# Attention scores in three double PSUM banks, projection units in one

**Trace summary.** How to read it: one execution, slowest core, us unless ns; L and a number is a source line. 1 busy time by engine, 2 the same in 40 slices (tenths; PEclk the granted TensorE clock), 3 DMA queues, 4 the chain that set the end, 5 groups by cost and what they waited for, 6 DMA issues and landing times.

```text
span 1055.2 us, 16791 instructions; the slowest of 8 cores (1047.0 to 1055.2 us)
## 1 busy us (share of the span) xinstructions
PE 990.8 (94%) x5972; PEld 444.9 (42%) x6034; DVE 555.8 (53%) x1064; ACT 548.1 (52%) x846; POOL 191.6 (18%) x191
## 2 busy tenths in 40 slices
PE   3999998899999999999989699999999999999998
PEld 1444444454334444334434244444444444444443
DVE  5568979767556656556579740021130433744523
ACT  2245363356889999888984353333333354331321
POOL 2021414310010002000112128670000000123020
PEclk9899999999999999999999899999999999999999
DMA  8982469463344017243364999952400026032222
GB/s 161 212 230 45 116 130 184 81 149 62 65 83 95 19 34 135 56 79 66 124 215 66 146 152 154 211 100 54 81 1 1 1 40 120 7 114 80 41 80 80
DMA packets 102689, 102.10 MB, mean 97 GB/s; under 512 B 69200, under 2 KB 83152, under 8 KB 101328
## 3 DMA queue, kind: packets, MB, share of 16 engines
q0 software_dynamic: 21216, 54.74, 27.6%
q1 hardware_dynamic: 81392, 46.27, 19.1%
HBM read 91.75 MB, written 16.78 MB: 103 GB/s over the span
## 4 chain that ended last, share of the span: by engine, by line
PE 70%; DVE 17%; issue 5%; ACT 3%; DMA 3%; SPq 2%; DVEq 0%; ACTq 0%
PE db L1633 10%; PE db L1599 10%; PE ub L963 8%; PE sd L1153 7%; PE db L371 7%; PE ct L1198 6%; PE db L397 6%; PE db L385 5%; PE ub L973 4%; DVE st L436 3%; PE db L1612 3%; PE ub L1016 2%; PE db L1586 1%; DVE st L1731 1%; DVE S L1728 1%
## 5 line engine op out<-in xcount | busy, mean ns | idle before, releaser
L1166 ACT ACTIVATE AT<-sd 128x512 bf16<-128x512 f32 (+3 forms) x384 | 170.8, 522 | 7.0 <-PE sd L1153 6.9
L1683 ACT ACTIVATE HM<-db,csts 128x512 bf16<-128x512 f32 x128 | 80.7, 684 | 139.0 <-PE db L1599 139.0
L1172 ACT ACTIVATE AT<-sd 128x1024 bf16<-128x1024 f32 (+1 forms) x128 | 125.8, 983 | 35.0 <-PE sd L1153 33.1
L1633 PE MATMUL db<-HM,f2U 128*128 128x512 bf16 x500 | 119.2, 379 | 2.6 <-ACT HM L1683 2.0
L1599 PE MATMUL db<-P,f1V 128*128 128x512 bf16 x504 | 119.8, 379 | 0.5
L1153 PE MATMUL sd<-QK 48*128 48x512 bf16 (+3 forms) x640 | 92.5, 351 | 4.5 <-ACT AT L1172 2.3
L1198 PE MATMUL ct<-AT,VA 128*64 128x512 bf16 (+3 forms) x640 | 88.6, 353 | 7.5 <-DVE AT L1180 5.9
L1779 DVE CAST P<-db 128x1024 bf16<-128x1024 f32 x4 | 4.9, 1225 | 137.9 <-PE db L1633 137.9
L1633 PEld LDWEIGHTS db<-HM,f2U 128*128 128x128 bf16 x512 | 49.9, 98 | 62.9 <-issue 3.7
L1599 PEld LDWEIGHTS db<-P,f1V 128*128 128x128 bf16 x512 | 49.9, 98 | 61.0 <-issue 1.2
L371 PE MATMUL db<-XKa,wk 128*128 128x512 bf16 x250 | 58.3, 392 | 5.4 <-DVE XKa L486 4.9
(11 more groups left out here) (174 smaller groups left out, 1398.2 us busy)
## 6 DMA issues: line engine op xcount, KB each, us to landing
S<-xs POOLq DMA_DIRECT2D x32, 512.0 KB, 12.0
x_out<-S SPq DMA_DIRECT2D x15, 512.0 KB, 2.7
xs<-X SPq DMA_DIRECT2D x3, 2048.0 KB, 10.9
QK<-QS SPq DMA_DIRECT2D x48, 96.0 KB, 2.5
wr<-wrT POOLq DMA_DIRECT2D x4, 1024.0 KB, 18.1
wv<-wvT POOLq DMA_DIRECT2D x4, 1024.0 KB, 26.5
X<-x_in SPq DMA_DIRECT2D x2, 2048.0 KB, 13.4
f1V<-fc1V POOLq DMA_DIRECT2D x16, 256.0 KB, 9.9
```

The costliest lines, as they stand in the source:

```text
L1166: m = act.activation(AT[q % 4][:, TB * s + off:TB * (s + 1)], SD[:, b0 + off:b0 + TB], AF.Exp, scale=0.125).then_inc(a_exp, 1)
L1172: act.activation(c3(AT[q % 4])[:, :, off:TB], SD[:, b0:b0 + 2 * TB].rearrange("p (s t) -> p s t", t=TB)[:, :, off:TB], AF.Exp, scale=0.125 ...
L1633: m = pe.matmul(DB[2 + p2 // 2][:, TB * (p2 % 2):TB * (p2 % 2 + 1)], f2U[ic // 8][:, 512 * (ic % 8) + 128 * p2:512 * (ic % 8) + 128 * (p2 ...
L1683: m = act.activation(HM[i % 4][:, TB * e:TB * (e + 1)], DB[job_db[("H", b, i)]][:, TB * e:TB * (e + 1)], AF.Gelu_apprx_tanh, bias=scol("fc ...
```

**Timings so far.**

- time, median of 3 runs: 1054.29 us (1054.15 to 1054.97)
- profiled execution: 1056.73 us, span 1055.2 us on the slowest core
- TensorE busy: 990.8 us (94%)
- ScalarE busy: 548.1 us (52%)
- VectorE busy: 555.8 us (53%)

**Task.**

```python
x = layernorm(hidden)
Q = einsum('bsd,dhr,hre->bhse', x, q_U, q_V) + q_b      # 16 heads of 64, rank 48
K, V likewise
attn = softmax(where(causal, Q @ K.T / 8, -1e9))        # 2048 x 2048 for each head
ctx  = attn @ V
attn_out = ctx @ out_U @ out_V + out_b
```

**Modification.** From tile 40 (the second pair) on, the scores go round three double banks (six banks), each tile takes one exponential, and scores of tile q wait for the whole exponential of tile q-3. The contexts move into the bank that was the units' first (from block 4 on), and the units keep one bank. A step gets a second place for units, `after`, behind the contexts; a unit ends only in the first place, ahead of the contexts, and the next one may begin in the second. The pace (`RATIO`) and some of the units' earliest and latest steps are altered.

```diff
-        SD = ps.enter_context(nc.psum_tensor("sd", [128, 5 * TB], F32))
-        CT = ps.enter_context(nc.psum_tensor("ct", [128, TB], F32))
+        SD = ps.enter_context(nc.psum_tensor("sd", [128, 6 * TB], F32))
         UB = [ps.enter_context(nc.psum_tensor("ub%d" % i, [128, TB], F32)) for i in range(2)]
+    with ExitStack() as ps:
+        ps.enter_context(nc.psum_tensor("below", [128, 5 * TB], F32))
+        CTB = [ps.enter_context(nc.psum_tensor("ct%d" % i, [128, TB], F32)) for i in range(2)]
...
-    RATIO = (1.4, 1.18, 1.15, 1.15, 1.1, 1.09, 1.08, 1.05)
+    after = [[] for _ in range(STEPS * NP)]
+    ONE = STEPS
+    RATIO = (1.4, 1.2, 1.17, 1.14, 1.12, 1.1, 1.05, 0.97)
...
             left += room(g, ratio(g))
+            if g >= ONE:
+
+                for part in (slots[g], after[g]):
+                    while left > 0 or (cur and due <= g) or (part is not after[g] and
+                                                             any(x[1] <= g + 1 for x in long + short)):
+                        if cur is None:
+                            ready = [x for x in long + short if x[0] <= g and (
+                                part is not after[g] or x in long)]
+                            if not ready:
+                                break
+                            x = min(ready, key=lambda x: x[1])
+                            (long if x in long else short).remove(x)
+                            cur, due, i = x[2], x[1], 0
+                        n = matmuls(cur) - i
+                        if due > g:
+                            n = min(n, max(1, round(left / cost(cur))))
+                        if part is after[g]:
+                            n = min(n, matmuls(cur) - 1)
+                        part.append((cur, i, i + n))
+                        i += n
+                        left -= n * cost(cur)
+                        if i == matmuls(cur):
+                            assert g <= due, (cur, g, due)
+                            cur = None
+                            break
+                        if part is after[g]:
+                            break
+                    if cur:
+                        break
+                left = min(left, 600.0)
+                continue
...
-            if opened is not None:
+            if g >= ONE:
+                k = 1
+            elif opened is not None:
                 k = 1 - unit_bank[opened]
...
     def sd_bank(q, s):
 
-        return (2 * q + s) % 5
+        return (2 * q + s) % 5 if q < 40 else 2 * ((q - 40) % 3) + s
 
     def split(q):
 
-        return q % 2 == 1 or q % 5 == 2
+        return q < 40 and (q % 2 == 1 or q % 5 == 2)
...
-        if q >= 2:
-            pe.wait_ge(a_exp, exps[q - 2, 0])
+        if sd_free[q]:
+            pe.wait_ge(a_exp, sd_free[q])
...
             if before:
                 pe_av(pe, before[0], before[1], 2 * before[2])
                 pe_av(pe, before[0], before[1], 2 * before[2] + 1)
+            for u, i0, i1 in after[step_of(p, j, n)]:
+                pe_unit(pe, u, i0, i1)
```

More of the change, by code:

```diff
@@ L862, in build_program @@
     jobs = [j for m in range(1, NM) for j in chunk_jobs(m)]
-    jobs += [(STEPS + 2 * (2 * p + h - 8), STEPS + 2 * (2 * p + h - 8) + 3, ("Wk", p, h))
+    jobs += [(STEPS + 2 * (2 * p + h - 8), STEPS + 6 + 3 * (2 * p + h - 8), ("Wk", p, h))
              for p in range(4, 8) for h in range(2)]
-    jobs += [(STEPS * 2, step_of(4, t // 4, 0) - 4, ("V", 1, t)) for t in range(NT)]
+    jobs += [(STEPS * 2 + 8, step_of(4, t // 4, 0) - 4, ("V", 1, t)) for t in range(NT)]
     merge = [("A", jc, h) for jc in range(6) for h in range(2)] + [("ob",), ("bo", 0), ("bo", 1), ("fb",)]
-    since = {"A": STEPS * 4 + 14, "ob": STEPS * 5 + 18, "bo": STEPS * 6, "fb": STEPS * 6 + 6}
+    since = {"A": STEPS * 4 + 14, "ob": STEPS * 5 + 18, "bo": STEPS * 6 + 6, "fb": STEPS * 6 + 10}
     for i, u in enumerate(merge):
         g = since[u[0]] + (2 * i if u[0] == "A" else 5 * u[1] if u[0] == "bo" else 0)
-        jobs.append((g, g + (6 if u[0] == "A" else 12), u))
+        jobs.append((g, g + (14 if u[0] in ("A", "ob") else 12), u))
     jobs += [(STEPS * 6 + 10, STEPS * 8 - 2, ("W", hc, h)) for hc in range(6) for h in range(2)]
@@ L873, in build_program @@
     unit_no, unit_bank, unit_prev = {}, {}, {}
-    starts = [(u, True, True) for u in early + prelude] + [
-        (u, i == 0, n == matmuls(u)) for s in slots for u, i, n in s]
+    starts = [(u, True, True, 0) for u in early + prelude] + [
+        (u, i == 0, n == matmuls(u), g) for g in range(STEPS * NP) for u, i, n in slots[g] + after[g]]
     on_bank, opened = [None, None], None
-    for u, first, last in starts:
+    for u, first, last, g in starts:
         if first:
-            if opened is not None:
+            if g >= ONE:
+                k = 1
+            elif opened is not None:
                 k = 1 - unit_bank[opened]
@@ L1124, in sd_bank @@
     def sd_bank(q, s):
-        return (2 * q + s) % 5
+        return (2 * q + s) % 5 if q < 40 else 2 * ((q - 40) % 3) + s
     def split(q):
-        return q % 2 == 1 or q % 5 == 2
-    exps, n = {}, 0
+        return q < 40 and (q % 2 == 1 or q % 5 == 2)
+    exps, sd_free, held, n = {}, {}, {}, 0
     for q in range(40 * NP):
+        sd_free[q] = max(held.get(sd_bank(q, s), 0) for s in range(2))
         for s in range(2):
@@ L1136, in build_program, with ct @@
             exps[q, s] = n + (s == 0 and not split(q))
+        for s in range(2):
+            held[sd_bank(q, s)] = exps[q, s]
     NEXP = n
+    def ct(k):
+        return CTB[0 if k < 4 else 1]
     def pe_qk(pe, p, j, i):
@@ L1148, in pe_qk @@
             pe.wait_ge(F0.sig, 16)
-        if q >= 2:
-            pe.wait_ge(a_exp, exps[q - 2, 0])
+        if sd_free[q]:
+            pe.wait_ge(a_exp, sd_free[q])
+        if q == 42:
+            pe.wait_ge(c_tr, 4)
         for s in range(2):
@@ L1189, in pe_av @@
                 pe.wait_ge(c_tr, k)
+                if k == 4:
+                    pe.wait_ge(u_ev, done(*on_bank[0]))
             else:
@@ L1197, in pe_av @@
             h = (2 * p + s) % 8
-            m = pe.matmul(CT[64 * s:64 * s + 64, off:TB],
+            m = pe.matmul(ct(k)[64 * s:64 * s + 64, off:TB],
                           VA[p // 4][:, 512 * i + 64 * h:512 * i + 64 * (h + 1)],
@@ L1208, in dve_inv @@
     def dve_inv(dve, k):
-        dve.transpose(ctt[k % 2][:, :], CT[:, :])._wait_ge(
+        dve.transpose(ctt[k % 2][:, :], ct(k)[:, :])._wait_ge(
             a_av, tile_no(k // 4, k % 4, 4 * (k % 4) + 3) + 1).then_inc(c_tr, 1)
@@ L1338, in dve_norms @@
                 dve_norm(dve, k)
-    v_first = min(g for g, s in enumerate(slots) for u, i0, i1 in s if u[:2] == ("V", 1))
+    v_first = min(g for g in range(STEPS * NP) for u, i0, i1 in slots[g] + after[g] if u[:2] == ("V", 1))
     def dve_phase1(dve):
@@ L1556, in pe_job @@
                 pe.wait_ge(a_exp, NEXP)
-            if u[1] == 2:
+            if u[1] == 3:
                 pe.wait_ge(c_tr, 32)
-            if u[1] == 3:
                 pe.wait_ge(u_ev, NU)
```

**Outcome.** Slower: a run takes 2.9% more time than it did.

The changed kernel is slower: 1086.37 us (median of 4 runs, 1084.15 to 1088.53) against 1054.62 us (median of 4 runs, 1054.15 to 1054.97), a ratio of 1.029 with a 95% interval of 1.0272 to 1.0307, or about 32 us. In all medians and ratios of this document, executions in which some cores ran at a clearly lower clock and that took over 1.5% longer are left out. The prediction had the side right and the size wrong: 1060 us, with 1071 as the upper end. The profiled execution took 1084.15 us, with a span of 1082.5 us on its slowest core, core 2.

What follows compares the result with a forecast made beforehand. The prediction took TensorE to set the pace in attention (busy 44.45 of 45 us). 24 us added less 17 removed made attention's end 7 us slower, and what follows starts later: 1060 us, between 1045 and 1071.

Steps and rivals of the forecast that it cites:

- the price of the one bank: In attention's last seven pairs, 60 of 72 long units wait about 0.4 us for VectorE's copy: 24 us added on TensorE.
- the gain from looser scores: In attention's last seven pairs, second score tiles stop waiting for half an exponential: 0.24 us in half of 140 steps, about 17 us.
- The way to the other side: Looser scores also take up block-end stalls, copies mostly covered, two thirds of waiting goes: about 1047 us; faster by over 0.2%: 0.40.

**Why the prediction was right on the side and wrong on the size.**

In the kernels compared here with parts of the change, 60 transposing transfers are replaced by plain ones of the same bytes. In the kernel before that leaves attention as it was (327.8 us from the first to the last scores for 327.6, median of the cores) and takes 1051.14 us.

**The main cause.** With one PSUM bank for the units, TensorE cannot begin a unit until VectorE has copied the one before out of that bank, and the contexts that lie between are shorter than the copy. With the scores and exponentials of before and the new dealing, going from two unit banks to one moved the kernel from 1048.58 to 1082.3 us, attention from 323.8 to 359.7 us and TensorE's waits for unit copies from 0 to 30 us. With the whole change and the next unit moved behind the following scores, one bank took 1053.41 us where it had taken 1082.07 (0.9994 and 1.0251 of the kernel before that was timed beside each). TensorE was 99% busy in the stretch of 345 to 390 us before (44.45 of 45 us), so what it waits there is added to the time.

**Right in kind, low in size: the price of the one bank.** The prediction put a copy and its signals at 0.90 us, the contexts over it at 0.53 us, and 60 waits of 0.4 us: 24 us. The trace has 58 to 60 waits of 30.1 to 30.6 us in all, about 0.52 us each, and 4.5 us of such waits were there before. That the count fits is in part luck: on core 2, nine of the waits follow units of a single part (their copies write WB and AoT), which the prediction did not count. And the time lost is more than the waits: the second bank alone was worth 36 us of attention. On core 7, at a granted clock of 0.99 with one bank and with two, it was 33.4 us (323.1 to 356.5). The Trainium skill ("Perfetto Trace Analysis", section "Matmuls") says that independent groups of matrix products should go round different PSUM banks, so that one group's copy overlaps the next group's products. The traces agree: with two banks 4.5 us of waits for copies under the old dealing and none under the new, with one bank 30 us.

**Wrong: the gain from looser scores.** The step that failed is the 17 us to be won where scores wait for half an exponential, taken as 0.24 us in half of 140 steps. It rested on one pair of rows, 0.79 us at 402.53 us against 0.55 at 404.89, and was multiplied by a guessed share. The shorter row was no fair base: its second tile is narrower (384 columns for 512), and two full tiles with nothing in the way take 0.61 us, as in the step before:

```profile
400.85 0.61 PE L1153 MATMUL sd<-QK 48*128 48x512 bf16 x4
...
L1153 PE MATMUL sd<-QK x4: 323/355/387, 404.9 to 405.1; 48*128 48x512 bf16 x2, 48*128 48x384 bf16 x2
```

So the wait in that instance was 0.18 us, and it is not frequent. Set against the median length of pairs of the same widths, 32 of the 140 steps in the kernel before are over 0.08 us longer on core 0, and the excess of all 140 adds up to 7.0 to 7.6 us on each core. That, and the 1.5 to 2.5 us of waits before scores, is all that looser scores could have won. With one unit bank the old scores have an excess of 6.0 to 7.4 us and the new ones 2.4 to 4.8, about 3 us less; with the units' waits moved away it is 5.6 to 7.1 us in spite of the new scores. With one bank, attention got 2 us shorter with the new scores (359.7 to 357.7), and the time did not change (1082.3 and 1082.07 us). ScalarE could not use its shorter work either, since it waited for scores: 68.0 us in the changed kernel's attention on core 2, 26.1 before on core 0.

**Missed: the new dealing and the clock.** The prediction gave the new dealing of the units no term; with the old scores and two unit banks it made attention 4 us shorter (327.8 to 323.8). The granted clock of TensorE between 280 and 545 us was 0.99 to 1.00 on the cores before and 0.94 to 0.99 after. Core 7, at 0.99 after, has 25.6 us more attention; core 2, at 0.94, 33.6 us more, with nearly the same net change of waits (22.8 and 21.9 us). So on core 2 some 12 us are not in the waits; by an estimate from the two clocks, 5% of 265 us, the lower clock accounts for 13 us. The metric is the slowest core, so this counts. What brought the clock down stays open. The kernels with about 30 us of waits had 0.94 to 0.99, but the new dealing with two banks, without one wait for a copy, had 0.97 to 0.99 too; no run here separates the dealing, the waits and the clock.

The sum of attention's medians, then, is 36 us for the one bank (30 of them in waits), less 4 for the new dealing, less 2 for the looser scores: 30 us, instead of 24 less 17. The side came out right because the wait for the copy was reasoned rightly. Of the 23 us that are missing, 15 lie in the gain of 17 and 12 in the price of 24, less 4 for the dealing.

**The way to the other side** that the prediction named, the copies mostly covered, did not come with the change as made, but is what moving the next unit behind the next scores did; it ended level with the kernel before (a ratio of 0.9994, where the kernel before itself has 0.9952 without the transposing), not ahead.

**What to carry to other kernels.**

Before a PSUM bank is taken from a producer to give to another, set the length of the copy out of it, with its signals, against the work that lies between the last product into the bank and the next one: what is uncovered is paid each time, on the busiest engine. Where one bank must do, put enough other products of the same engine between (here contexts and scores, about 1.0 us, over a copy of 0.9 us). And size a gain from removed waits by the sum of those waits over the stage, against instructions of the same shape, not by one instance times a guessed share: 17 us were claimed where all 140 steps together were 7.0 to 7.6 us longer than usual.

**What the runs showed that I had not expected.**

The granted clock of TensorE fell in bursts in the second half of attention. Windows of core 2 of the changed kernel (length, busy time of TensorE, of its weight loads, VectorE, ScalarE, GpSimd, then clock, DMA share, GB/s):

```profile
498.00:501.00 3.00, 2.71 (x62) 1.71 (x60) 1.70 (x5) 1.83 (x5) 0.00 (x0) 1.00 0.39 92
501.00:504.00 3.00, 2.58 (x20) 1.33 (x20) 2.79 (x10) 2.27 (x4) 0.00 (x0) 0.56 0.02 4
504.00:507.00 3.00, 3.00 (x18) 0.79 (x16) 2.69 (x6) 2.20 (x3) 0.00 (x0) 0.50 0.01 3
...
510.00:513.00 3.00, 3.00 (x19) 0.96 (x20) 1.98 (x6) 1.84 (x4) 0.53 (x1) 0.50 0.42 90
...
516.00:519.00 3.00, 2.85 (x20) 0.83 (x16) 2.69 (x5) 2.82 (x4) 0.53 (x1) 1.00 0.47 76
```

0.50 is 1.2 GHz and 1.00 is 2.4 GHz. Just before it fell TensorE ran narrow products, as the timeline of that stretch shows:

```profile
498.76 1.15 PE L1026 MATMUL ub<-bcst,oU 128*128 128x1 bf16 x40
499.84 0.57 PE L1247 MATMUL ct<-AT,VA 128*64 128x512 bf16 x4
...
501.05 0.38 PE L1020 MATMUL ub<-vVT,oU 128*128 128x128 bf16 x4 [0.16 <-DVE oB L1106]
```

At 0.50 TensorE reads as fully busy (3.00 of 3.00 us) while it does less: two full score tiles took 1.04 us from 504.12 us and 0.61 us from 491.94, at 1.00. The narrow products alone don't bring the clock down: the kernel before ran the same 8 and 40 of them (on core 2 from 480.94 to 483.41 us) at 1.00, and was at 1.00 in the 45 us after. Over 490 to 530 us the eight cores had 0.74 to 0.96 after, 0.96 to 1.00 before, and 0.92 to 1.00 under the new dealing with two unit banks and no wait for a copy. What makes it fall, and why on some cores more than on others, isn't settled by these runs.
